# Layer 0's skip products as two row halves: 64-row operands side by side, each half into its own bank

## The chip, the cores and the metric

The kernel runs on the eight cores of one Trainium2 chip, a sample for each core, with no traffic between cores. The metric is the device time of the slowest core in microseconds.

## What is computed

Two layers on `x` of shape (8, 256, 256, 64), each a residual block around a Fourier layer with a 1x1 skip product. The change touches the skip product of layer 0, `X @ W_res`.

```python
def _L0_conv_ref(X, W_res, b_res, fw0, fw1):
    res = X @ W_res + b_res
    X_ft = jnp.fft.rfft2(Xc, s=(r, r), norm='ortho')
    top = jnp.einsum('bixy,ioxy->boxy', X_ft[:, :, :modes, :modes], w0)
    bot = jnp.einsum('bixy,ioxy->boxy', X_ft[:, :, r - modes:, :modes], w1)
    ...
    return jax.nn.silu(Xo + res)

x = x + _L0_conv_ref(_gn(x), L0_conv_W_res, L0_conv_b_res, L0_conv_fw0, L0_conv_fw1)
x = x + _L1_conv_ref(_gn(x), L1_conv_conv, L1_conv_skip_kernel, L1_conv_skip_bias)
```

`_gn` is a group norm over 32 groups, `_L1_conv_ref` a Fourier layer of the same kind with its own skip product and no silu.

## The kernel before

Each core holds its sample as (h, w, c), with h on the 128 partitions in two blocks (hb) and w in eight steps of 32 columns. Five passes follow each other: a first pass over x for statistics and the forward transform, the mixing of layer 0's modes, the pass of layer 0, the mixing of layer 1, and the pass of layer 1.

The pass of layer 0 (`layer0_pass`) works on 64 chunks of 128 x 512 numbers: 128 values of h, 8 values of w, 64 channels. For chunk ch

- TensorE makes the skip product (`skip_product`, L986) into one of four PSUM banks Rp. The stationary operand is `xts`, x in transposed form, which comes from memory in units of two chunks with the channels of an even w on partitions 0 to 63 and those of the odd w beside it on partitions 64 to 127. The moving operand is `Wskip`, 128 x 128, the scaled W_res twice on the diagonal and zeros elsewhere. Four products of 128x128 by 128x128 in fp32 fill the bank;
- TensorE adds the Fourier part (L998): one product in fp16 with the table G16 as stationary and 512 columns of S16 as moving operand. It closes the sum and counts `z_ready`;
- ScalarE takes silu of the bank into `act_out` (L1059, three buffers; counts `out_act`);
- GpSimd adds `act_out` to x in `tiles` (L1093; counts `x1_ready`).

The loop runs over steps t from -8. At step t TensorE issues the sum product of chunk t, then the skip product of chunk t + 3, which waits until the silu of chunk t - 1 has freed the bank; then, where a table says so, S products (L558, from the modes to S16, which ScalarE and VectorE split into fp16 parts), the forward transform over h (L173) of tiles already finished, its turning (L182) and the transform over w (L194). The first four skip products stand at steps -8, -6, -4 and -2, ahead of the S products. L173 and L194 use the array as four tiles of 32 columns, all else in this pass the whole array. VectorE takes the statistics of the new x (L220) in the same steps. SP loads xts units (L366) when `skipped` shows that a unit's place is free, stores and reloads one step of x, and brings the first weights of layer 1.

An fp32 product is issued as two pairs of weight load and product, so the trace has 512 skip instructions of each kind for 256 products.

Of the kernel before, what the change touches and what calls it, by code (L numbers as in the profile page):

```python
# [25 lines left out]
ALU = mybir.AluOpType  # L26
# [3 lines left out]
P = 128  # L30
CORES = 8
H = W = 256
C = 64
G = 32
M = 16
HB = H // P
CH = 512
MW = 32
# [3 lines left out]
SLOTS = 7  # L42
FIRST_SLOTS = 5
FIRST_SLOT = (0, 1, 3, 4, 0, 1, 2, 3)
COLUMNS0 = (4, 5, 6, 7, 3, 0, 1, 2)
# [3 lines left out]
SCH = HB * MW * C // CH  # L49
NCH = MSTEPS * SCH  # L50
HC = NCH // 2
# [10 lines left out]
XC = 2  # L62
XUNITS = NCH // XC
XT = 4
# [66 lines left out]
def program(nc, x, xt, W0, b0, fw, conv, W1, b1, tab_d, tab_f32, tab_g, tab_join0, tab_join1, tab_r, out):  # L131
# [4 lines left out]
    with ctx:  # L136
# [23 lines left out]
        Wskip = keep("Wskip", [P, P])  # L160
# [124 lines left out]
        def wait_past(eng, sem, value):  # L285

            if not (isinstance(value, int) and value <= 0):
                eng.wait_ge(sem, value)
# [577 lines left out]
        def layer0_pass(S16):  # L866
            KR = 33
            K3 = 3 * KR
            AO = 3
            with ExitStack() as c:  # L870
# [6 lines left out]
                def banks(name, count):  # L877
                    return [c.enter_context(nc.psum_tensor(f"{name}{j}_1", [P, CH], F32)) for j in range(count)]

                BR, BF, AHEAD = 4, 2, 4  # L880
                WHOLE = MSTEPS - 3
                ENTRIES = WHOLE + (MSTEPS - WHOLE) * HB
                AHEAD1_AT = (38, 44, NCH, NCH + 1, NCH + 2, NCH + 3)
# [8 lines left out]
                act_out = sb("act_out", [P, AO, CH])  # L892
                Rp, Sp, Fp = banks("Rp", BR), banks("Sp", 2), banks("Fp", BF)
# [4 lines left out]
                x1_ready = sem("x1_ready")  # L898
# [1 line left out]
                skip_in = sem("skip_loaded")  # L900

                def chunk(ch):
                    return tiles[:, ch // SCH % SLOTS, ch // (SCH // HB) % HB, CH * (ch % (SCH // HB)):CH * (ch % (SCH // HB)) + CH]

                def wait_x1(eng, st, blocks=HB):
                    eng.wait_ge(x1_ready, SCH * st + SCH // HB * blocks)
# [28 lines left out]
                @block.sync  # L935
                def _(sp):
                    def next_xt(u):

                        sp.wait_ge(skipped, XC * (u - XT + 1))
                        load_xt(sp, u)  # L940

                    def load_ahead(b):
                        if b < 2:

                            sp.wait_ge(z_ready, HC)
                        elif b < 4:

                            sp.wait_ge(skipped, NCH - XC * XT // 2 * (3 - b))
                        else:
                            sp.wait_ge(z_ready, NCH)  # L950
                        load_weights(sp, 1, b, ahead1[b], ahead1_in[b])

                    def store(st):
                        wait_x1(sp, st)
                        sp.dma_start(x1d[:, MW * st:MW * st + MW, :].rearrange("(b p) w c -> p b w c", b=HB),
                                     tiles[:, SLOT0[st]].rearrange("p b (w c) -> p b w c", c=C)).then_inc(stored[st], 16)

                    def load(st):

                        sp.wait_ge(stored[st - SLOTS], 16)  # L960
                        sp.wait_ge(bn_done, st - SLOTS + 1)
                        sp.wait_ge(f_free, misc.index(("h", st - SLOTS)) + 1)
                        load_x(sp, st)
                    todo = [(XC * (u - XT + 1) - AHEAD + 1, next_xt, u) for u in range(XT, XUNITS)]
                    todo += [(key, load_ahead, b) for b, key in enumerate(AHEAD1_AT)]
                    todo += [(SCH * (st + 1) + 3, store, st) for st in range(MSTEPS - SLOTS)]
                    todo += [(SCH * (st - SLOTS) + 21, load, st) for st in range(SLOTS, MSTEPS)]
                    for _, transfer, i in sorted(todo, key=lambda item: item[0]):
                        transfer(i)

                    load_skip(sp, 1, skip_in)
                    sp.wait_ge(skip_in, SKIP_LOADS)
                    for s in stored:
                        sp.wait_ge(s, 16)

                @block.tensor
                def _(pe):
                    def skip_product(ch):

                        wait_past(pe, out_act, ch - BR + 1)  # L980
                        u = ch // XC
                        if ch % XC == 0:
                            pe.wait_ge(xt_loaded[u % XT], 16 * (u // XT + 1))
                        for i in range(4):
                            wp = 4 * (ch % XC) + i
                            last = nc.tensor.matmul(Rp[ch % BR][:, P * i:P * i + P], xts[:, u % XT, P * wp:P * wp + P], Wskip[:, :],  # L986
                                                    start=i == 0, stop=False)
                        last.then_inc(skipped, 1)

                    for t in STEPS:  # L990

                        if t in (-8, -6, -4, -2):
                            skip_product(t // 2 + AHEAD)
                        if 0 <= t < NCH:
                            if t in S_NEEDED:
                                pe.wait_ge(s_done, S_NEEDED[t])
                            hb, w0 = t // 4 % HB, (MW * COLUMNS0[t // SCH] + 8 * (t % 4)) % (W // 2)
                            nc.tensor.matmul(Rp[t % BR][:, :], G16[0:K3, P * hb:P * hb + P],  # L998
                                             S16[0:K3, t // HC, w0:w0 + 8, :].rearrange("p w c -> p (w c)"),
                                             start=False, stop=True).then_inc(z_ready, 1)  # L1000
                        if AHEAD <= t + AHEAD - 1 < NCH:
                            skip_product(t + AHEAD - 1)
                        if t in S_AT:
                            n = S_AT[t]
                            if n < S_EARLY:
                                pe.wait_ge(q_ready, n * QG // S_EARLY + 1)

                            wait_past(pe, s_done, s_before(n))
                            s_product(s_bank(Sp, Fp, n), Q16, n, 1 - S_OPS[n][0]).then_inc(s_ready, 1)
                        if t in H0_AT:  # L1010
                            m = H0_AT[t]
                            st = misc[m][1]
                            wait_past(pe, f_free, m - BF + 1)
                            if m < BF:

                                pe.wait_ge(s_done, S_EARLY)
                            wait_x1(pe, st, 1)
                            dft_h(tiles[:, SLOT0[st]], Fp[m % BF], 0, 4, (0,))
                        for m in FWD_AT.get(t, []):
                            kind, bank = misc[m][0], Fp[m % BF]  # L1020
                            if misc[m] == ("h", MSTEPS // 2):

                                pe.wait_ge(f_free, m)
                                dft_w(Zbank, Yt, 0, 4, (1,), (1, 0))
                            if kind == "h":
                                wait_x1(pe, misc[m][1])
                                last = dft_h(tiles[:, SLOT0[misc[m][1]]], bank, 0, 4, (1,))
                            else:
                                wait_past(pe, f_free, m - BF + 1)
                                if kind != "t" or misc[m][2] == 0:  # L1030

                                    pe.wait_ge(f_free, m)
                                if kind == "t":
                                    last = turn(bank, Ysb, misc[m][2])
                                elif kind == "w":
                                    last = dft_w(Zbank, Yt, 0, 4, (0,), (1, 0))
                                else:
                                    combine(bank, Zsb, 1, (0, 1))
                                    norm_squares_by_pe(pe, Nbank, norm_sems[1])
                                    last = combine(bank, Zsb, 1, (2, 3))  # L1040
                            last.then_inc(f_ready, 1)
                            if kind == "w":

                                pe.wait_ge(link, JOINED)
                                norm_means_by_pe(pe, Nbank, norm_sems[1])

                    pe.wait_ge(skip_in, SKIP_LOADS)
                    norm_shift_by_pe(pe, Nbank, norm_sems[1])
# [37 lines left out]
                @block.gpsimd  # L1086
                def _(pool):
                    rows_by_pool(pool, Q16, high, third)
                    for ch in range(NCH):
                        if ch % SCH == 0 and ch // SCH >= FIRST_SLOTS:  # L1090
                            pool.wait_ge(x_back[ch // SCH - FIRST_SLOTS], 16)
                        pool.wait_ge(out_act, ch + 1)
                        nc.gpsimd.tensor_tensor(chunk(ch), chunk(ch), act_out[:, ch % AO, :], ALU.add).then_inc(x1_ready, 1)  # L1093

                @block.vector
                def _(v):
# [246 lines left out]
```

## Time and profile before

| | us |
|---|---|
| median of the two runs shown (410.0 and 424.88) | 417.44 |
| the profiled execution's own time | 410.07 |
| its span on the slowest core (core 7) | 408.2 |
| TensorE busy in the span | 317.7 (78%) |
| VectorE, ScalarE, GpSimd busy | 256.8, 216.1, 88.8 |
| skip products, busy in all (L986) | 73.9 |

The busy time of TensorE counts each product to its modelled end, so that products which follow each other overlap in it. The pace is read better from the starts of a timeline than from the busy sum. "PE" are products, "PEld" the weight loads.

### The profile page before, as it was taken

To read this page: it belongs to the slowest core of one execution; us is meant where nothing else is said; L and a number is where in the kernel's file an instruction comes from. 1 tells how busy PE (TensorE), PEld (TensorE's weight loads), DVE (VectorE), ACT (ScalarE), POOL (GpSimd) and SP (SyncE) were. 2 spreads that over 40 slices of the span, in tenths; PEclk is the share of its full clock that TensorE was granted. 3 is DMA by queue.
4 is the path that set the end of the run, shared out by engine and by line. 5 is a ranking of instruction groups with operands and counts; after the bars stand their busy time and mean duration, and the time that the engine had idled before them with its cause. 6 is when DMAs were issued, how large, how long until landed. Compare 5 with 4: busy or idle time off the path is not lost. (4 is left out here: it accounts for less than half of the span.)

```text
span 408.2 us, 9165 instructions; the slowest of 8 cores (396.7 to 408.2 us)
## 1 busy us (share of the span) xinstructions
PE 317.7 (78%) x3636; PEld 231.5 (57%) x3636; DVE 256.8 (63%) x821; ACT 216.1 (53%) x362; POOL 88.8 (22%) x82
## 2 busy tenths in 40 slices
PE   0667778554672688999999999654839999999996
PEld 0113314353561477988787777334527777777773
DVE  0099399560000382267995998973179899987774
ACT  1123325510221564677866545644466899977774
POOL 0000000020000022778887798300020000000000
PEclk9998999957579555999999999898775999999999
DMA  8997999999959511477868844806000384444447
GB/s 202 317 343 234 322 327 349 339 338 323 303 153 283 214 53 51 156 265 252 284 236 298 263 165 156 308 0 230 3 2 0 99 314 208 193 170 196 200 193 289
DMA packets 15103, 88.06 MB, mean 216 GB/s; under 512 B 1780, under 2 KB 2388, under 8 KB 7892
## 3 DMA queue, kind: packets, MB, share of 16 engines
q1 hardware_dynamic: 15060, 87.47, 62.2%
q8 instruction: 29, 0.48, 0.5%
q14 instruction: 14, 0.11, 0.1%
HBM read 68.59 MB, written 18.87 MB: 214 GB/s over the span
## 5 line engine op out<-in xcount | busy, mean ns | idle before, releaser
L1093 POOL TENSOR_TENSOR tiles<-tiles,act_out 128x512 f32<-128x512 f32 x64 | 80.5, 1273 | 29.9 <-ACT act_out L1059 29.4
L986 PE MATMUL Rp<-Wskip,xts 128*128 128x128 f32 x512 | 73.9, 290 | 2.1 <-PEq L587 1.8
L986 PEld LDWEIGHTS Rp<-Wskip,xts 128*128 128x128 f32 x512 | 70.4, 204 | 8.1 <-ACT act_out L1059 3.1
L220 DVE BATCH_NORM_STATS2 bst<-tiles 128x6 f32<-128x64 f32 (+1 forms) x352 | 57.3, 243 | 7.7 <-POOL tiles L1093 7.7
L220 DVE BATCH_NORM_STATS2 rows<-tiles 128x6 f32<-128x256 f32 x128 | 42.2, 411 | 27.0 <-DMA tiles<-in_x 27.0
L1059 ACT ACTIVATE act_out<-Rp,itau 128x512 f32<-128x512 f32 x64 | 43.6, 684 | 21.5 <-PE Rp L998 20.4
L1263 DVE SCALAR_TENSOR_TENSOR Tl<-Tp,q,Th 128x512 f16<-128x512 f32 x64 | 47.3, 742 | 9.9 <-ACT Th L1233 9.9
L173 PE MATMUL Yp<-tiles,tab 128*64 128x512 f32 x128 | 35.1, 700 | 23.1 <-DMA Rt<-in_tab_r 13.3
L573 DVE TENSOR_TENSOR S<-Sp,Sh 99x512 f16<-99x512 f32 (+1 forms) x56 | 38.2, 682 | 21.9 <-ACT Sh L566 21.5
L1233 ACT ACTIVATE Th<-Tp,q 128x512 f16<-128x512 f32 x64 | 43.8, 685 | 13.3 <-PE Tp L1196 12.7
L566 ACT ACTIVATE Sh<-Sp,tab 99x512 f16<-99x512 f32 (+1 forms) x56 | 38.2, 686 | 9.2 <-PE Sp L558 7.3
L633 DVE COPY Ob_m<-Op_m 128x512 f32<-128x512 f32 x8 | 5.5, 692 | 59.6 <-PE Op_m L828 59.6
L1196 PE MATMUL Tp<-tab,tiles 128*128 128x128 f32 x256 | 40.2, 283 | 0.1
L173 PEld LDWEIGHTS Yp<-tiles,tab 128*64 128x64 f32 x128 | 9.8, 158 | 46.8 <-issue 18.3
L460 ACT ACTIVATE xts<-Yp 128x512 f32<-128x512 f32 x16 | 9.6, 598 | 47.1 <-PE Yp L173 47.1
L1196 PEld LDWEIGHTS Tp<-tab,tiles 128*128 128x128 f32 x256 | 31.4, 146 | 3.7 <-DVE Tl L1263 0.5
L558 PE MATMUL Sp<-D,rows 96*99 96x64 f16 (+3 forms) x320 | 26.8, 225 | 6.5 <-DVE rows L539 6.5
L558 PEld LDWEIGHTS Sp<-D,rows 96*99 96x99 f16 (+1 forms) x320 | 25.4, 140 | 9.9 <-DVE rows L539 7.3
L530 POOL COPY rows<-rows 32x528 f16<-32x528 f16 (+1 forms) x6 | 5.3, 904 | 103.2 <-ACT rows L521 103.2
L998 PE MATMUL Rp<-S,G 99*128 99x512 f16 x64 | 25.1, 398 | 1.5 <-DVE S L573 1.5
L758 ACT ACTIVATE rows<-Ob_m 128x512 bf16<-128x512 f32 x16 | 10.1, 631 | 28.2 <-DVE Ob_m L633 27.9
L1208 PE MATMUL Rp<-Th,Whi 128*128 128x512 f16 x64 | 24.5, 383 | 0.1
(179 smaller groups left out, 449.1 us busy)
## 6 DMA issues: line engine op xcount, KB each, us to landing
tiles<-in_x SPq DMA_DIRECT2D x11, 2048.0 KB, 17.5
xts<-in_xt SPq DMA_DIRECT2D x32, 512.0 KB, 4.6
out<-xts SPq DMA_DIRECT2D x10, 1024.0 KB, 4.2
tiles<-in_fw SPq DMA_DIRECT2D x4, 2048.0 KB, 17.0
more_weights_ahead<-in_fw SPq DMA_DIRECT2D x3, 2048.0 KB, 32.8
S<-in_conv SPq DMA_DIRECT2D x6, 1024.0 KB, 6.7
out<-rows SPq DMA_DIRECT2D x4, 1024.0 KB, 3.9
xts<-in_fw SPq DMA_DIRECT2D x1, 2048.0 KB, 15.9
```

The costliest lines, as they stand in the source:

```text
L173: last = nc.tensor.matmul(bank[rows * t:rows * t + rows, :], Fh[:, hb, 0:rows], tile[:, hb].rearrange("p (w c) -> p w c", c=C)[:, wide * j ...
L220: return nc.vector.bn_stats(bst[:, st, g, :], tiles.rearrange("p t b (w c) -> p (t b w) c", c=C)[:, :, 2 * g:2 * g + 2])
L558: last = nc.tensor.matmul(bank[0:K3, width * u:width * u + width], Q16[:, o0 + u].rearrange("p a k -> p (a k)"), D16[:, P * half + w0:P * ...
L566: return nc.scalar.activation(Sh[0:K3, n % 2, :].rearrange("p (w o) -> p w o", o=o), bank[0:K3, :].rearrange("p (o w) -> p w o", o=o), ACT ...
L573: return nc.vector.tensor_tensor(S16[0:K3, half, w0:w0 + width, o0:o0 + o], bank[0:K3, :].rearrange("p (o w) -> p w o", o=o), Sh[0:K3, n % ...
L986: last = nc.tensor.matmul(Rp[ch % BR][:, P * i:P * i + P], xts[:, u % XT, P * wp:P * wp + P], Wskip[:, :], start=i == 0, stop=False)
L998: nc.tensor.matmul(Rp[t % BR][:, :], G16[0:K3, P * hb:P * hb + P], S16[0:K3, t // HC, w0:w0 + 8, :].rearrange("p w c -> p (w c)"), start=F ...
L1059: nc.scalar.activation(act_out[:, ch % AO, :], Rp[ch % BR][:, :], ACT.Silu, scale=itau[:, 0:1])\
L1093: nc.gpsimd.tensor_tensor(chunk(ch), chunk(ch), act_out[:, ch % AO, :], ALU.add).then_inc(x1_ready, 1)
L1196: last = nc.tensor.transpose(Tp[t % BT][:, P * i:P * i + P], tiles[:, SLOT1[st], hb, P * wp:P * wp + P], ident)
L1233: nc.scalar.activation(Th[:, t % NT, :], Tp[t % BT][:, :], ACT.Copy, scale=q[:, 0:1]).then_inc(th_ready, 1)
L1263: nc.vector.scalar_tensor_tensor(out=Tl[:, t % NT, :], in0=Tp[t % BT][:, :], scalar=q[:, 0:1], in1=Th[:, t % NT, :], op0=ALU.mult, op1=ALU ...
```

## The change

A skip block now makes two chunks at once. A chunk no longer holds 8 neighbouring w but the even or the odd ones of 16. For each of 8 pairs of w there are two products: rows 0 to 63 of xts (the even w) with the upper diagonal block of Wskip into the even chunk's bank, and rows 64 to 127 (the odd w) with the lower block into the odd chunk's bank. That is 16 products with a 64-row, 128-column stationary operand and 64 moving columns for two chunks, where there were eight of 128 rows and 128 moving columns. The blocks stand at steps -8 and -4, and from step 4 on at each even step ahead of its sum product; the wait on `out_act` asks for the silu of chunk t - 3. The sum product reads S16, and GpSimd's addition reads and writes tiles, with a stride over every other w.

```diff
-                BR, BF, AHEAD = 4, 2, 4
+                BR, BF = 4, 2
...
                 def chunk(ch):
-                    return tiles[:, ch // SCH % SLOTS, ch // (SCH // HB) % HB, CH * (ch % (SCH // HB)):CH * (ch % (SCH // HB)) + CH]
+                    pair = ch % (SCH // HB) // 2
+                    return tiles[:, ch // SCH % SLOTS, ch // (SCH // HB) % HB, 2 * CH * pair:2 * CH * pair + 2 * CH]\
+                        .rearrange("p (w two c) -> p two w c", two=2, c=C)[:, ch % 2]
...
-                    todo = [(XC * (u - XT + 1) - AHEAD + 1, next_xt, u) for u in range(XT, XUNITS)]
+                    todo = [(XC * (u - XT + 1) - 1, next_xt, u) for u in range(XT, XUNITS)]
...
-                    def skip_product(ch):
-
-                        wait_past(pe, out_act, ch - BR + 1)
-                        u = ch // XC
-                        if ch % XC == 0:
-                            pe.wait_ge(xt_loaded[u % XT], 16 * (u // XT + 1))
-                        for i in range(4):
-                            wp = 4 * (ch % XC) + i
-                            last = nc.tensor.matmul(Rp[ch % BR][:, P * i:P * i + P], xts[:, u % XT, P * wp:P * wp + P], Wskip[:, :],
-                                                    start=i == 0, stop=False)
-                        last.then_inc(skipped, 1)
+                    def skip_products(u):
+
+                        wait_past(pe, out_act, XC * u + 2 - BR)
+                        pe.wait_ge(xt_loaded[u % XT], 16 * (u // XT + 1))
+                        for wp in range(8):
+                            for odd in range(2):
+                                rows = slice(C * odd, C * odd + C)
+                                last = nc.tensor.matmul(Rp[(XC * u + odd) % BR][:, C * wp:C * wp + C],
+                                                        xts[rows, u % XT, P * wp:P * wp + P], Wskip[rows, rows],
+                                                        start=wp == 0, stop=False)
+                                if wp == 7:
+                                    last.then_inc(skipped, 1)
 
                     for t in STEPS:
 
-                        if t in (-8, -6, -4, -2):
-                            skip_product(t // 2 + AHEAD)
+                        if t in (-8, -4):
+                            skip_products(t // 4 + 2)
+                        if 4 <= t < NCH and t % 2 == 0:
+                            skip_products(t // 2)
                         if 0 <= t < NCH:
                             if t in S_NEEDED:
                                 pe.wait_ge(s_done, S_NEEDED[t])
-                            hb, w0 = t // 4 % HB, (MW * COLUMNS0[t // SCH] + 8 * (t % 4)) % (W // 2)
+                            hb, w0 = t // 4 % HB, (MW * COLUMNS0[t // SCH] + 16 * (t % 4 // 2)) % (W // 2)
                             nc.tensor.matmul(Rp[t % BR][:, :], G16[0:K3, P * hb:P * hb + P],
-                                             S16[0:K3, t // HC, w0:w0 + 8, :].rearrange("p w c -> p (w c)"),
+                                             S16[0:K3, t // HC, w0:w0 + 16, :].rearrange("p (w two) c -> p two w c", two=2)[:, t % 2],
                                              start=False, stop=True).then_inc(z_ready, 1)
-                        if AHEAD <= t + AHEAD - 1 < NCH:
-                            skip_product(t + AHEAD - 1)
...
-                        nc.gpsimd.tensor_tensor(chunk(ch), chunk(ch), act_out[:, ch % AO, :], ALU.add).then_inc(x1_ready, 1)
+                        nc.gpsimd.tensor_tensor(chunk(ch), chunk(ch), act_out[:, ch % AO, :].rearrange("p (w c) -> p w c", c=C), ALU.add).then_inc(x1_ready, 1)
```

The order of instructions on TensorE, first at the steps where S products stand between the chunks. Before (L986 is the skip product, L998 the sum product, L558 an S product; names are output<-operands, then the output's size):

```order
L998 MATMUL Rp_1<-S_1,G 128x512
L986 MATMUL Rp_1<-Wskip,xts 128x128 x4
L558 MATMUL Sp_1<-D,rows 99x128 x4
L998 MATMUL Rp_1<-S_1,G 128x512
L986 MATMUL Rp_1<-Wskip,xts 128x128 x4
```

And now (L987 is the skip product, L1003 the sum product; the 16 skip products alternate between the banks of the two chunks):

```order
L987 MATMUL Rp_1<-Wskip,xts 128x64 x16
L1003 MATMUL Rp_1<-S_1,G 128x512
L558 MATMUL Sp_1<-D,rows 99x128 x4
L1003 MATMUL Rp_1<-S_1,G 128x512
L558 MATMUL Sp_1<-D,rows 99x128 x4
```

The skip products of two chunks stand together ahead of the first one's sum, and two S products follow each other with only a sum product between.

Then the late steps without S products, around a transform over h (L173). Before:

```order
L173 MATMUL Fp_1<-tiles,tab 32x512 x4
L998 MATMUL Rp_1<-S_1,G 128x512
L986 MATMUL Rp_1<-Wskip,xts 128x128 x4
L998 MATMUL Rp_1<-S_1,G 128x512
L986 MATMUL Rp_1<-Wskip,xts 128x128 x4
```

And now:

```order
L173 MATMUL Fp_1<-tiles,tab 32x512 x4
L987 MATMUL Rp_1<-Wskip,xts 128x64 x16
L1003 MATMUL Rp_1<-S_1,G 128x512 x2
L987 MATMUL Rp_1<-Wskip,xts 128x64 x16
L1003 MATMUL Rp_1<-S_1,G 128x512 x2
L987 MATMUL Rp_1<-Wskip,xts 128x64 x16
L1003 MATMUL Rp_1<-S_1,G 128x512
L173 MATMUL Fp_1<-tiles,tab 32x512 x4
L1003 MATMUL Rp_1<-S_1,G 128x512
```

A block of 16 stands between two sum products, or directly behind L173; the sum products come in twos. At the pass's start, before:

```order
L986 MATMUL Rp_1<-Wskip,xts 128x128 x4
L558 MATMUL Sp_1<-D,rows 99x64 x16
L986 MATMUL Rp_1<-Wskip,xts 128x128 x4
L558 MATMUL Fp_1<-D,rows 99x64 x16
L986 MATMUL Rp_1<-Wskip,xts 128x128 x4
```

And now:

```order
L987 MATMUL Rp_1<-Wskip,xts 128x64 x16
L558 MATMUL Sp_1<-D,rows 99x64 x16
L558 MATMUL Fp_1<-D,rows 99x64 x16
L987 MATMUL Rp_1<-Wskip,xts 128x64 x16
```

The second chunk's skip products moved ahead of the first S products, and the third's behind the second group.

## Rows read from the trace of the kernel before

**Rows 1.** The cores: span and mean granted clock, and both dies.

```profile
core 1: 396.7 us, clock 0.886
...
core 7: 408.2 us, clock 0.882
die 0 (median of its cores): 402.3 us, clock 0.880
die 1 (median of its cores): 402.9 us, clock 0.881
```

**Rows 2.** Busy time in stretches: length, each engine's busy time and instructions, clock, DMA.

```profile
143.00:158.60 15.60, 12.49 (x96) 12.03 (x96) 11.37 (x21) 8.92 (x13) 2.73 (x3) 0.56 0.20 68
...
165.00:210.00 45.00, 45.00 (x428) 37.47 (x427) 31.04 (x105) 34.88 (x55) 34.40 (x28) 1.00 0.74 258
210.00:255.40 45.40, 45.40 (x359) 34.63 (x360) 38.27 (x229) 26.27 (x39) 38.68 (x32) 1.00 0.62 211
```

**Rows 3.** Waits from 163 to 255 us: total, times, longest.

```profile
DVE S L573 <- ACT Sh L566: 20.4, 13, 9.5
ACT act_out L1059 <- PE Rp L998: 19.0, 28, 2.0
POOL tiles L1093 <- ACT act_out L1059: 18.0, 32, 1.8
...
PEld Rp L986 <- ACT act_out L1059: 1.9, 7, 0.3
```

**Rows 4.** Timeline of TensorE's products, late in the pass: start, us, line.

```profile
247.23 0.38 PE L998 MATMUL Rp<-S,G 99*128 99x512 f16 x1
247.45 1.05 PE L986 MATMUL Rp<-Wskip,xts 128*128 128x128 f32 x8
248.34 0.38 PE L998 MATMUL Rp<-S,G 99*128 99x512 f16 x1
248.56 1.05 PE L986 MATMUL Rp<-Wskip,xts 128*128 128x128 f32 x8
249.45 0.38 PE L998 MATMUL Rp<-S,G 99*128 99x512 f16 x1
...
253.88 0.38 PE L998 MATMUL Rp<-S,G 99*128 99x512 f16 x1
254.19 1.07 PE L173 MATMUL Fp<-tiles,tab 128*32 128x512 f32 x8
255.19 0.60 PE L998 MATMUL Rp<-S,G 99*128 99x512 f16 x2
```

**Rows 5.** The chain that ended last, in layer 1's pass: start, us.

```profile
316.98 0.22 PE Rp L1212 x2
317.20 0.22 PE Rp L1216
317.42 0.34 PE Sp L558 x8
...
370.14 0.44 PE Tp L1196 x4
```

**Rows 6.** Line L986: duration in ns, least/median/most.

```profile
L986 PEld LDWEIGHTS Rp<-Wskip,xts x512: 186/192/337, 143.6 to 253.7; 128*128 128x128 f32 x171
```

**Rows 7.** Line L797: loads of 64 fp32 columns.

```profile
L797 PEld LDWEIGHTS Jp_m<-Ob_m,rows x16: 137/138/138, 120.8 to 121.8; 128*64 128x64 f32 x16
L797 PE MATMUL Jp_m<-Ob_m,rows x16: 219/222/222, 121.0 to 121.9; 128*64 128x64 f32 x16
```

**Rows 8.** Timeline around L797.

```profile
120.99 1.09 PE L797 MATMUL Jp_m<-Ob_m,rows 128*64 128x64 f32 x16
```

**Rows 9.** Timeline of L212, two column halves: products, then loads.

```profile
269.72 1.09 PE L212 MATMUL Fp<-Rt,Xall 128*64 128x128 f32 x16
...
269.72 0.85 PEld L212 LDWEIGHTS Fp<-Rt,Xall 128*64 128x64 f32 x16
```

**Rows 10.** GpSimd's additions: their durations, and the last in the timeline.

```profile
L1093 POOL TENSOR_TENSOR tiles<-tiles,act_out x64: 1262/1272/1365, 160.0 to 257.8; 128x512 f32<-128x512 f32 x64
...
252.85 6.22 POOL L1093 TENSOR_TENSOR tiles<-tiles,act_out 128x512 f32<-128x512 f32 x5 [0.40 <-ACT act_out L1059]
```

**Rows 11.** Timeline of TensorE's products at the pass's start.

```profile
145.76 1.60 PE L558 MATMUL Sp<-D,rows 96*99 96x64 f16 x16 [1.04 <-DVE rows L539]
147.17 2.06 PE L986 MATMUL Rp<-Wskip,xts 128*128 128x128 f32 x8
149.09 1.59 PE L558 MATMUL Fp<-D,rows 96*99 96x64 f16 x16
...
155.56 1.56 PE L558 MATMUL Fp<-D,rows 96*99 96x64 f16 x16
```

**Rows 12.** DMA issues: KB each, us from issue to landing.

```profile
xts<-in_xt SPq DMA_DIRECT2D x32, 512.0 KB, 4.6
```

## The prediction

> **What bounds the kernel now.** I read the cores first: all eight lie within 396.7 to 408.2 us and both dies show a clock of 0.88, so this execution is undisturbed [rows 1]. Its own time is 410.07 us, 1.9 us more than the slowest span. My sum is made against that 410.07; the two runs shown are 410.0 and 424.88 (median 417.44), so the profile stands for the lower one.
>
> Next the table of stretches, cut at the stages of the program [rows 2]. The layer-0 pass, which the change touches, runs from 143 to 255.4 us. Between 165 and 255.4 us TensorE is busy in all of its 45.00 and 45.40 us at a granted clock of 1.00 (the 2.4 GHz level), while GpSimd fills 76% and 85%, VectorE and ScalarE less. The waits in that stretch say the same [rows 3]: ScalarE's silu waits for TensorE's sum (19.0 us), GpSimd for the silu (18.0 us), VectorE for ScalarE. TensorE's side waits for ScalarE only 1.9 us in 7 times. So a microsecond on TensorE here is a microsecond of the kernel.
>
> What TensorE does is in the timeline of four steps [rows 4]: a sum product (L998) at 247.23, eight skip instructions from 247.45, the next sum at 248.34. A skip product in fp32 is two instruction pairs, so eight instructions are four 128x128 products, 0.89 us a chunk. 64 chunks are 57 us of TensorE at full clock: the largest single item.
>
> **What one skip instruction waits for.** 0.89 us over 8 is 0.111 us each. The moving side of 128 columns would explain this: the turning products L1196 also move 128 fp32 columns, and four take 0.44 us in the chain, 0.110 each [rows 5], as long as 256 fp16 columns of L1212 (two in 0.22 us): an fp32 instruction passes its columns twice. But the load side explains it as well. One skip load takes 192 ns in the median [rows 6]; a load of 64 fp32 columns takes 138 ns [rows 7]. 64 columns more cost 54 ns, so 128 columns occupy the load path for about 0.107 us. Where both sides are halved (L797, loads of 64 and products of 64 columns), 16 pairs take 1.09 us with a tail of 0.22, 0.058 each [rows 8]. Where only the moving side is small, the load decides: L558 loads 93 fp16 columns and moves 64 in that stretch, and eight take 0.34 us, 0.043 each [rows 5], which is about 93 columns at one per 2.4 GHz cycle (0.039), not 64 (0.027). So loads and products now take turns at being hidden behind each other, and both are full.
>
> **What the change does to them.** The stationary side is the transposed input (xts), the moving side Wskip. The old Wskip had 128 columns, half of them zero blocks; the new product moves 64 columns. The stationary operand still has 128 columns, now 64 rows high, and there are twice as many: 16 loads and 16 products a chunk, in two row halves. Moving work per half: 64 columns, about 0.055 us. Load work per half: 128 columns, 0.111 us. Even if the two halves load fully side by side, two chunks need 16 rounds of 0.111 us, 1.78 us, exactly what they need today (2 x 0.89). The halved side was not alone in setting the pace.
>
> Do the halves load side by side? No row of before has row halves. The nearest is L212, with two column halves: 16 loads and 16 products of 128 moving columns in 1.09 us with a tail of 0.27 [rows 9], so 0.10 to 0.11 for each pair of halves; they do run side by side. I take the same for row halves. The bounds are one after the other (32 x 0.111 = 3.55 us for two chunks) and, below, a load that takes half the time since it has half the rows (16 x 0.058 = 0.93 us).
>
> One rule of the Trainium skill bears on the lower bound. "TensorE: Matmul & The Clock Gate", LDWEIGHTS (loading the stationary operand), says that a load's time goes by its columns and that the number of rows does not matter. By it the round stays at 0.111 and the sum below stands; loads here of 64 and 128 columns (138 and 192 ns) agree, loads of fewer rows no run shows.
>
> **What it adds: changes of the array's form.** Today the form changes only around L173, L194 (32-column tiles). Its price stands in the timeline [rows 4]: from a sum product to a skip product 0.22 us (248.34 to 248.56), from a sum product to L173 0.31 us (253.88 to 254.19), so 0.09 to 0.10 us for emptying the array. L173's eight instructions are two rounds of twice 512 columns, four times the 0.213 us that 512 fp16 columns take (0.22 in [rows 5]), 0.85; they start at 254.19 and the next sum at 255.19, 1.00 later, so the way back costs 0.10 plus some 0.03 to 0.05 of a load that nothing hides. In the new order a block of two chunks stands alone between such products of the full array (order rows above), so it has a change on each side: 0.10 in, 16 x 0.111, a last product of 0.05, 0.10 out and 0.01 of uncovered load, 2.04 us against 1.78 today. I take +0.25 us.
>
> There are 32 blocks. Thirty of them lie at steps 4 to 62: 30 x 0.25 = +7.5 us. Seven of these follow directly behind L173 of an odd step (13, 21, ... 61), where the array changes form anyway: -0.7. The skip product now waits for the silu of three chunks earlier, which is over by then, where it waited for the one just issued: the 1.9 us of waits [rows 3] go. At the end GpSimd runs late today (five adds in a row from 252.85, the last over at 259.1, 3.65 us after the last sum [rows 10]); with more room per chunk it is about 0.3 us less late.
>
> The first two blocks run at half clock (0.56 in [rows 2]). Today PE is free until 145.76 and then runs S products and three skip groups without a gap to 157.1 [rows 11]. New: first block 143.6 to 147.4 (16 x 0.213 and the edges), four S products of 0.7 to 150.5 (the second pair needs rows ready at 149.04), second block to 154.4, four S products to 157.2. Sum: +0.1 to +0.3, taken as 0.3. The skip products of the first four chunks thus move past S products and not past the wait.
>
> What else is moved: the xt loads on SP fire when a pair is used up, as before, and land before the pair's turn comes round: 4.6 us each [rows 12] against six to eight steps of 1.1 us or more; in SP's queue one xt load changes places with the store of x1, and the weights ahead keep theirs but for one xt load. Queued behind the wait in a block on TensorE are the two sums and the S product, and ScalarE and GpSimd wait for these; sums now come in twos with 2.3 us between, GpSimd's two adds take 2.54 us (1272 ns each [rows 10]) against 2.48 of the shortest pair of steps, so it stays just level. Its operands become 8 runs of 64; I cost that at nothing, and the sum product's strided moving side too, as L173 streams runs of 32 at full rate.
>
> Sum: 7.5 - 0.7 - 1.9 - 0.3 + 0.3 = +4.9 us: **415.0 us** against 410.07, 1.2% longer. A kernel of this noise shows only some 2% as different from no change.
>
> **Rivals.**
> 1. The halves load one after the other. Block 0.10 + 3.55 + 0.16 = 3.81 us, +2.03 each; x30 = +61, with the cold blocks (+6.8) and the small gains (-2.9) +65: 475 us. It decides as soon as the round exceeds about 0.13 us (+0.3 us a block, +9 us). For it: one load path for the array could be shared. Against: L212 and L173's tiles load side by side. Chance 0.14.
> 2. In a row half the load is not hidden behind the half's own product. Round 0.107 + 0.053 + 0.005 = 0.165; block +1.1, x30 = +33, cold +3.4, less 2.9: 443 us. Against: in the column halves the next load starts while the product runs [rows 9]. Chance 0.08.
> 3. Faster: half-height loads take half the time. Block 1.19 us, -0.59 x30 = -18, with the waits -20; but then GpSimd sets the pace (64 x 1.272 = 81.4 us of a stage of 99), which leaves about -15: 395 us. Chance 0.08. "TensorEngine Tiling (Array Packing)" of the Trainium skill, Theoretical Speedup, promises up to 2x for a contraction of 64 or less; applied to the whole skip product that is this rival. The rows above give that factor to the moving side alone.
> 4. GpSimd's adds get longer by their 8 runs. From 1.6 us each (64 x 1.6 = 102 us) they set the stage; 420 to 430 us. Against: the innermost run stays contiguous. Chance 0.04.
>
> **How the numbers follow.** The forecast's case (side by side, load-bound) has 0.62, the four rivals 0.14, 0.08, 0.08, 0.04, the rest (S products that wait when two follow each other closely, a clock that rises later) 0.04. Its own range is 411 to 420: each block between +0.15 and +0.40 us. The range over cases leaves out rival 1 and most of rival 3: 404 to 445. Within the forecast's case 418.2 (2%) is passed in about one of eight. Faster by over 2%: 0.09. Within 2%: 0.57. Slower: 0.34.
>
> **What would show it.** In the new profile skip loads of still about 190 ns, in blocks of 32 loads; from the sum before a block to the sum behind it about 2.25 us (3.9 or 4.0 for rival 1, 3.1 for rival 2, 1.4 for rival 3); products of some 220 ns; 0.31 us from a full-array fp16 product to the block; TensorE still at 100% from 165 to 260 us and the last sum about 5 us later than 255.42; no wait of TensorE's side for the silu; adds of 1.27 us. I am wrong if the round is not 0.111 us, or if TensorE stops being the engine that is waited for.

## The result and the profile after

The changed kernel takes 431.87 us in the median (427.5 to 438.57), the kernel before 409.78 us. The ratio is 1.052, with a 95% interval of 1.048 to 1.056: 5% slower, 22 us, where 415.0 us (1.2% longer) had been forecast. The new time lies inside the stated range of 404 to 445 us and on its slow side, but more than four times the forecast +4.9 us was lost. The ratio compares executions in which both dies agree in time and clock; the profiled one of the changed kernel (431.16 us) is not among them, as one die is 1.0% longer than the other, but cores at clocks down to 0.823 occur in those as well, and its stages are read core by core below.

The cores of the changed kernel differ somewhat more than those of before (13.6 us against 11.5), and their clock does too [rows 1]:

```profile
core 0: 418.7 us, clock 0.855
core 1: 426.2 us, clock 0.831
core 2: 429.3 us, clock 0.816
...
core 7: 419.2 us, clock 0.858
```

The longest spans belong to the lowest clocks. What the skip block itself does is seen best late in the pass, at full clock. The timeline of TensorE's products on core 2 (start, us, line; L987 is the skip product, L1003 the sum), which answers to [rows 4]:

```profile
265.84 2.00 PE L987 MATMUL Rp<-Wskip,xts 64*128 64x64 f32 x32
267.78 0.61 PE L1003 MATMUL Rp<-S,G 99*128 99x512 f16 x2
268.31 2.00 PE L987 MATMUL Rp<-Wskip,xts 64*128 64x64 f32 x32
270.25 0.61 PE L1003 MATMUL Rp<-S,G 99*128 99x512 f16 x2
270.78 2.00 PE L987 MATMUL Rp<-Wskip,xts 64*128 64x64 f32 x32
272.72 0.39 PE L1003 MATMUL Rp<-S,G 99*128 99x512 f16 x1
```

A block starts at 268.31 and its sum follows at 270.25, 1.94 us later. From the second of the two sums to the next block (about 270.47 to 270.78) it is 0.31 us. Two chunks need 268.31 to 270.78, 2.47 us, where two steps of before need 2 x 1.11 = 2.22 us [rows 4]. That is the +0.25 us of the forecast. The loads of L987 answer to [rows 6] (ns, least/median/most):

```profile
L987 PEld LDWEIGHTS Rp<-Wskip,xts x1024: 182/188/335, 141.4 to 279.5; 64*128 64x128 f32 x171
L987 PE MATMUL Rp<-Wskip,xts x1024: 272/272/473, 141.4 to 279.6; 64*128 64x64 f32 x171
```

A load of 64 rows takes as long as one of 128 rows (188 against 192 ns). The loads of a block on their own:

```profile
227.27 1.86 PEld L987 LDWEIGHTS Rp<-Wskip,xts 64*128 64x128 f32 x32 [0.84 <-ACT act_out L1062]
```

Less the last load's 0.19 us, the 32 loads start within 1.67 us. In twos that is 15 steps of 0.111 us: the two halves load side by side.

The loss is earlier. The stretches of core 2 (length; busy time of PE, PEld, DVE, ACT and POOL; then the granted clock), which answer to [rows 2]:

```profile
156.60:165.00 8.40, 8.30 (x60) 6.23 (x60) 0.69 (x1) 4.68 (x8) 6.33 (x6) 0.50 0.18 64
165.00:185.00 20.00, 20.00 (x164) 16.43 (x164) 4.16 (x7) 8.06 (x13) 8.04 (x7) 0.50 0.37 117
185.00:205.00 20.00, 20.00 (x156) 16.21 (x154) 9.39 (x34) 7.29 (x12) 8.13 (x7) 0.50 0.41 147
205.00:210.00 5.00, 5.00 (x32) 2.51 (x32) 1.47 (x5) 2.28 (x4) 1.51 (x2) 0.53 0.31 108
210.00:230.00 20.00, 19.91 (x264) 14.85 (x264) 15.70 (x58) 13.25 (x23) 13.57 (x11) 1.00 0.65 239
```

From 165 to 205 us TensorE is busy without a gap, and yet its clock stays at 0.50, the 1.2 GHz level. Before, the same stretch ran at 1.00 [rows 2]. It is so on every core: over 170 to 180 us all eight cores of the kernel before read 1.00 and all eight of the changed kernel 0.50. Core 2, before and after:

```profile
170.00:180.00 10.00, 10.00 (x103) 7.99 (x102) 5.78 (x16) 7.64 (x13) 7.62 (x6) 1.00 0.74 245
170.00:180.00 10.00, 10.00 (x89) 9.20 (x88) 2.77 (x4) 3.76 (x7) 4.54 (x4) 0.50 0.25 92
```

The blocks then take nearly twice as long:

```profile
170.39 3.68 PE L987 MATMUL Rp<-Wskip,xts 64*128 64x64 f32 x32
174.01 0.61 PE L1003 MATMUL Rp<-S,G 99*128 99x512 f16 x1
...
176.29 3.68 PE L987 MATMUL Rp<-Wskip,xts 64*128 64x64 f32 x32
```

The block takes 3.62 us here (170.39 to 174.01) in place of 1.94, and the pair with its two sum products and the S products between them 5.90 (170.39 to 176.29). The other cores get the clock earlier. Cores 0 and 7 in order:

```profile
170.00:180.00 10.00, 10.00 (x90) 9.11 (x90) 2.77 (x4) 5.00 (x8) 5.01 (x4) 0.50 0.31 107
180.00:190.00 10.00, 10.00 (x108) 6.62 (x106) 3.40 (x11) 5.14 (x9) 4.30 (x4) 0.77 0.76 273
...
180.00:190.00 10.00, 10.00 (x138) 8.06 (x135) 5.71 (x21) 6.60 (x11) 5.71 (x5) 0.96 0.82 329
```

A mean of 0.77 over 180 to 190 puts core 0's rise near 184.6 (0.54 of the slice at full clock); 0.96 puts core 7's near 180.8; 0.53 over 205 to 210 puts core 2's near 209.7. In the kernel before, core 7 had it at 165 and core 2 at 161.3. What TensorE did just ahead of these rises is a transform over h (L173), on core 2 and on core 7:

```profile
206.48 1.93 PE L173 MATMUL Fp<-tiles,tab 128*32 128x512 f32 x8
178.16 1.93 PE L173 MATMUL Fp<-tiles,tab 128*32 128x512 f32 x8
```

It is the same on the other six: each of the eight rises (180.7 to 209.7 us) comes some 2 to 3 us behind the start of such a transform, on cores 0 and 7 of the first one, on cores 3 to 6 of the second, on cores 1 and 2 of the third.

So on core 2 some 48 us pass at half clock in place of full (161.3 to 209.7), which is 24 us of work. From its first to its last sum product it now takes 123.4 us (156.6 to 280.0), where it took 96.3 before (156.6 to 253.0): 27 us, the clock's 24 and 3 more. The other cores' stages grew by 14 to 27 us. The same estimate (half of the time that was added at 0.50 behind the first sum product) gives the clock 10 us on cores 0 and 7 and 14 to 23 on the others, and leaves 3 to 4 us on every core, which are the form changes less what the new order saves. Behind its last sum product core 2 took 149.6 us in this execution and 154.8 in the one of before, so that its whole span grew by 22 us (407.5 to 429.3) and not by 27.

### The profile page after: what moved, and what is told of

Read it like the earlier page. It is cut to its first block and busy times, and to the rows that moved or that the text cites. A ratio compares the mean times of both kernels' runs of the same rounds, so it can differ in the third digit from the quotient of the medians.

```text
span 429.3 us, 10189 instructions; the slowest of 8 cores (415.7 to 429.3 us)
## 1 busy us (share of the span) xinstructions
PE 348.3 (81%) x4148; PEld 247.8 (58%) x4148; DVE 258.0 (60%) x821; ACT 214.3 (50%) x362; POOL 88.5 (21%) x82
## 5 line engine op out<-in xcount | busy, mean ns | idle before, releaser
L1096 POOL TENSOR_TENSOR tiles<-tiles,act_out 128x512 f32<-128x512 f32 x64 | 80.2, 1272 | 56.7 <-ACT act_out L1062 56.4
L987 PEld LDWEIGHTS Rp<-Wskip,xts 64*128 64x128 f32 x1024 | 76.2, 232 | 14.9 <-issue 7.7
L987 PE MATMUL Rp<-Wskip,xts 64*128 64x64 f32 x1024 | 81.0, 321 | 1.9 <-PEq L587 1.8
L1062 ACT ACTIVATE act_out<-Rp,itau 128x512 f32<-128x512 f32 x64 | 42.4, 685 | 61.0 <-PE Rp L1003 60.7
L173 PE MATMUL Yp<-tiles,tab 128*64 128x512 f32 x128 | 35.6, 708 | 22.2 <-DMA Rt<-in_tab_r 12.1
L558 PEld LDWEIGHTS Sp<-D,rows 96*99 96x99 f16 (+1 forms) x320 | 30.2, 163 | 13.6 <-DVE rows L539 6.1
L173 PEld LDWEIGHTS Yp<-tiles,tab 128*64 128x64 f32 x128 | 10.0, 161 | 46.2 <-issue 18.6
L558 PE MATMUL Sp<-D,rows 96*99 96x64 f16 (+3 forms) x320 | 31.3, 246 | 5.6 <-DVE rows L539 5.5
L1003 PE MATMUL Rp<-S,G 99*128 99x512 f16 x64 | 26.7, 458 | 1.6 <-DVE S L573 1.6
L1215 PE MATMUL Rp<-G,S 93*128 93x256 f16 x128 | 24.6, 273 | 0.0
```

Source lines behind the costliest of these rows:

```text
L173: last = nc.tensor.matmul(bank[rows * t:rows * t + rows, :], Fh[:, hb, 0:rows], tile[:, hb].rearrange("p (w c) -> p w c", c=C)[:, wide * j ...
L558: last = nc.tensor.matmul(bank[0:K3, width * u:width * u + width], Q16[:, o0 + u].rearrange("p a k -> p (a k)"), D16[:, P * half + w0:P * ...
L987: last = nc.tensor.matmul(Rp[(XC * u + odd) % BR][:, C * wp:C * wp + C], xts[rows, u % XT, P * wp:P * wp + P], Wskip[rows, rows], start=wp ...
L1062: nc.scalar.activation(act_out[:, ch % AO, :], Rp[ch % BR][:, :], ACT.Silu, scale=itau[:, 0:1])\
L1215: nc.tensor.matmul(z[:, H * i:H * i + H], S16[0:K3, ch // HC, w0:w0 + 2, :].rearrange("p w c -> p (w c)"), G16[0:K3, :], start=False, stop ...
```

## The experiments

Theory A: the halved moving side makes the early blocks too thin for the clock to rise, so TensorE stays at 1.2 GHz for up to 45 us more; on top of this come the changes of the array's form, 0.25 us a block. Rivals: the new order and its waits (B); row halves as such, or the changes of form, hold the clock down or cost more than counted.

### The old products in the new order

```diff
-                        for wp in range(8):
-                            for odd in range(2):
+                        for ch in (XC * u, XC * u + 1):
+                            for i in range(4):
+                                wp = 4 * (ch % XC) + i
+                                last = nc.tensor.matmul(Rp[ch % BR][:, P * i:P * i + P], xts[:, u % XT, P * wp:P * wp + P], Wskip[:, :],
+                                                        start=i == 0, stop=False)
```

> The old skip products (128-row operand, 128 moving columns, whole array) in the new order: two chunks in a block at steps -8, -4 and each even step from 4, with the new wait and the new SP order. Theory A (the new order costs nothing; the loss is the late rise of TensorE's clock plus the changes of form): 407 to 411 us, ratio to before 0.995 to 1.003, clock at 2.4 GHz from about 157 to 166 us on every core, first to last sum product 96 us. Theory B (the loss comes from the pairing of the chunks and what waits for it): 418 us or more, with the clock rising late here too.

Measured: 409.91 us beside 409.72 us of the kernel before, ratio 0.998 (0.995 to 1.001). Its slowest core, core 0, stands at 1.00 from 165 us on:

```profile
145.00:155.00 10.00, 6.60 (x86) 6.18 (x85) 9.44 (x17) 6.18 (x10) 2.51 (x3) 0.94 0.33 105
155.00:165.00 10.00, 9.08 (x77) 7.97 (x78) 1.61 (x4) 6.33 (x11) 8.05 (x7) 0.83 0.23 68
165.00:175.00 10.00, 10.00 (x107) 7.98 (x105) 4.86 (x10) 7.21 (x13) 7.36 (x7) 1.00 0.74 227
```

The pairing of the chunks, the new waits, the doubled S products and SP's new order cost nothing in sum. Theory B falls. The strided sum product and addition, which this run lacks, take the same time in the changed kernel as before (0.38 to 0.39 us, and 1272 ns), so the loss lies in the skip products. The first line will matter below: with two chunks in a block the clock is already at 0.94 over 145 to 155 us, where all eight cores of the kernel before stand at 0.50.

### Row halves that move 128 columns

Wskip gets 192 columns (weights, zeros, weights). Each product moves 128 of them onto a footprint that two neighbouring products share; the second adds zeros where the first has its values. The result stays the same, and the array streams twice as much.

```diff
-                                last = nc.tensor.matmul(Rp[(XC * u + odd) % BR][:, C * wp:C * wp + C],
-                                                        xts[rows, u % XT, P * wp:P * wp + P], Wskip[rows, rows],
+                                at, half = C * (wp - wp % 2), C * (wp % 2)
+                                last = nc.tensor.matmul(Rp[(XC * u + odd) % BR][:, at:at + P],
+                                                        xts[rows, u % XT, P * wp:P * wp + P], Wskip[rows, half:half + P],
```

> The changed kernel with row halves, but each product moves 128 columns, 64 of weights and 64 of zeros, onto a footprint of 128 columns that two neighbouring products share; loads, number of instructions, form changes and order as in the change. Theory A (the clock rises late because the blocks stream half the columns per time): the clock rises at 157 to 170 us on all cores, blocks still 1.93 to 2.0 us at full clock, time 413 to 418 us, though the products do more. Theory B (64-row halves as such, or the changes of form, keep the clock down): clock as late as in the change, 181 to 210 us, time 431 us. Theory C (the load is not what bounds): the block gets longer than 2.0 us.

Measured: 416.22 us, ratio 1.015 (1.009 to 1.022). With twice the moving columns, and the same loads, number of instructions and form changes, it is about 15 us faster than the change (1.052 less 1.015). Stretches of core 7, its slowest:

```profile
155.00:165.00 10.00, 7.92 (x64) 5.90 (x66) 2.08 (x4) 5.42 (x9) 5.84 (x5) 0.66 0.15 52
165.00:175.00 10.00, 10.00 (x150) 8.13 (x148) 4.19 (x7) 6.90 (x13) 7.52 (x7) 1.00 0.44 124
```

Its timeline at full clock (L988 is the skip product here, L1004 the sum):

```profile
219.17 2.06 PE L988 MATMUL Rp<-Wskip,xts 64*128 64x128 f32 x32
221.16 0.39 PE L1004 MATMUL Rp<-S,G 99*128 99x512 f16 x1
```

The clock is up at 165 us at the latest, on all eight cores, with row halves and with all the changes of form. And the block takes 1.99 us, 0.05 more than with 64 moving columns: no more than the longer stream of the last product, an estimate (64 columns more, 0.05), so nothing per round. The moving side costs nothing here even at its old size, and halving it could win nothing. Nor is it the number of instructions that sets the pace: here it is 0.061 us for each load and product (1.94 over 32), and L558's pass at 0.043 [rows 5]. This run holds both findings: the load sets the pace, and with more streamed columns at the same pace the clock came up early.

### All 128 rows, 64 columns

```diff
-                                                        xts[rows, u % XT, P * wp:P * wp + P], Wskip[rows, rows],
+                                                        xts[:, u % XT, P * wp:P * wp + P], Wskip[:, rows],
```

> The order and the chunks of the change, but each product takes all 128 rows of the operand with 64 moving columns of Wskip (half of its rows zeros): no row halves, so no change of form, and 32 loads in one row group. It prices loads one after the other. Theory A: 32 loads at 0.111 us, 3.55 us a block at full clock, twice that at half clock; sum to block 0.22 us as in the kernel before; clock late, since as few columns move per time as in the change; 480 to 510 us. Rival: if the load were not the bound, the block would take 32 x 0.055 = 1.8 us and the time would be near 410.

Measured: 490.64 us in the profiled execution, 509.2 in the only other one. The timeline on core 4, late in the pass:

```profile
289.98 0.39 PE L1003 MATMUL Rp<-S,G 99*128 99x512 f16 x1
290.21 3.68 PE L987 MATMUL Rp<-Wskip,xts 128*128 128x64 f32 x32
293.73 0.60 PE L1003 MATMUL Rp<-S,G 99*128 99x512 f16 x2
```

And its stretches earlier on the same core:

```profile
175.00:185.00 10.00, 10.00 (x56) 9.34 (x56) 1.38 (x2) 2.50 (x4) 2.50 (x2) 0.50 0.16 52
185.00:205.00 20.00, 20.00 (x117) 18.13 (x115) 3.08 (x5) 6.35 (x10) 5.92 (x5) 0.50 0.22 63
```

32 loads in one row group take 3.52 us, 0.110 each: that is what row halves save by loading side by side, and the forecast had put it at 3.55 us in rival 1. From the sum to the block it is 0.23 us, not 0.31: without row halves there is no change of form. And the clock stays at 0.50 here too, with all 128 rows at work and TensorE busy throughout. So it is not the 64-row form that keeps it down; common to this kernel and the change is that few columns move while loads set the pace. The rise comes at 204 to 218 us here, on all eight cores behind the start of a transform over h again.

### The first five pairs whole, and its mirror

`skip_products(u)` takes the old products (and the old split of w) for u < 5, row halves for the 27 later pairs; the mirror swaps the two.

```diff
+                        if u < WHOLE_PAIRS:
+                            for ch in (XC * u, XC * u + 1):
...
+                        else:
+                            for wp in range(8):
```

> The changed kernel, but the first five pairs of chunks (0 to 9) use the old products and the old split of w; the 27 later pairs use row halves. Theory A (the late rise is made by the first blocks, and a risen clock stays): the clock rises at 157 to 170 us on all cores and stays up to about 260 us; time 414 to 418 us, 0.24 us for each of 27 blocks. Theory B (the row halves cannot hold the clock either, or cost more than their changes of form): clock down again within the pass, or 425 us and more.

Measured: 413.16 us, ratio 1.010 (1.005 to 1.015).

> The mirror of the run with five whole pairs: here the first five pairs (chunks 0 to 9) use row halves and the 27 later ones the old products, all in the new order. Theory A (blocks of row halves do not bring the clock up, whole products do): the clock is at 1.2 GHz through all five pairs and rises within about 7 us behind them, on all cores alike, some 174 to 185 us; the tenth sum product 23.3 us after the first as in the change (15.8 before); time 417 to 421 us with next to no form changes, so most of the change's loss is here with 5 of 32 blocks. Rival (the loss lies in the form changes of all blocks): 411 us or less.

Measured: 420.71 us beside 412.66 us, ratio 1.020 (1.015 to 1.024). Stretches of core 2, the slowest with the first five pairs whole:

```profile
165.00:175.00 10.00, 10.00 (x125) 8.44 (x123) 4.76 (x7) 7.61 (x14) 8.52 (x7) 1.00 0.52 156
210.00:250.00 40.00, 40.00 (x500) 28.36 (x500) 32.81 (x183) 21.03 (x32) 31.59 (x26) 1.00 0.65 221
```

And of core 4, the slowest of the mirror:

```profile
165.00:175.00 10.00, 10.00 (x91) 9.10 (x89) 2.77 (x4) 5.00 (x8) 5.16 (x5) 0.50 0.31 107
175.00:185.00 10.00, 10.00 (x76) 8.20 (x75) 2.08 (x3) 4.38 (x8) 3.77 (x3) 0.61 0.34 86
185.00:205.00 20.00, 20.00 (x183) 16.06 (x182) 15.17 (x55) 14.64 (x26) 14.43 (x12) 1.00 0.83 272
```

With five pairs whole the clock rises early (all eight cores are at 1.00 from 165 us) and stays at 1.00 though 27 blocks of row halves follow. The same steps 10 to 19 ran at 0.50 on core 2 of the change. So these blocks, with the transforms over h between them, do not lose a clock that is up; how long the blocks alone would hold it is not shown. In the mirror all eight cores are at 0.50 from 150 to 175 us, and their clocks rise at 176.5 to 182.7 us, each within the first whole block or right behind it and ahead of the first transform over h. On core 4 (L992 is the whole block, L1016 the sum):

```profile
178.34 3.76 PE L992 MATMUL Rp<-Wskip,xts 128*128 128x128 f32 x16
181.89 0.63 PE L1016 MATMUL Rp<-S,G 99*128 99x512 f16 x1
182.32 0.70 PE L558 MATMUL Sp<-D,rows 96*99 96x64 f16 x8
182.96 1.07 PE L173 MATMUL Fp<-tiles,tab 128*32 128x512 f32 x8
```

This block still takes 3.55 us, twice the 1.78 of full clock; L173's eight at 182.96 take 1.07 us, their full-clock time. Five of 32 pairs as row halves cost 8 us, twenty-seven others 4 us. The expectation of 23.3 us from the first sum product to the one behind the sixth block is met too (158.8 to 181.9 on core 4, 23.1). The two losses do not add up to the change's 22 us, since in the change the blocks behind the fifth pair go on at half clock (on core 2 up to step 19), while in the mirror whole products follow at once.

### Filling the start with products of zeros

If streamed columns bring the clock up, useless ones might raise it sooner than in the kernel before, which on core 7 runs from about 145 to 165 us at half clock. Behind each of the eight early S products, two (or four) fp16 products of 256 zero columns go into a bank that is cleared later or only gets zeros added. The base is the old products in the new order, and for the last run the kernel before. TensorE also waits for VectorE to clear the zeros, which makes its idle time ahead of the first skip product 2.06 us in place of 1.78.

```diff
                             s_product(s_bank(Sp, Fp, n), Q16, n, 1 - S_OPS[n][0]).then_inc(s_ready, 1)
+                            if n < S_EARLY:
+                                for _ in range(FILL):
+                                    nc.tensor.matmul(Rp[3][:, 0:2 * P], G16[0:96, 0:P], none[0:96, :], start=n < FILL_NEW, stop=n < FILL_NEW)
```

> The old products in the new order, and behind each of the eight early S products two useless fp16 products of 256 columns with a moving operand of zeros into the bank Rp3 (cleared later or added as zeros). A trial for a faster kernel. Theory A: the clock is up during most of 147 to 165 us and the path to the first sum product is then ScalarE and VectorE, so the first 16 chunks start some 2 to 4 us earlier: 405 to 408 us. If zeros or this density are not enough: the filler's own 8 x 0.43 us at half clock is added, 411 to 413 us.

Measured: 410.87 us beside 412.66 us of the kernel before, ratio 0.995 (0.991 to 0.998). Its slowest core, core 4:

```profile
145.00:155.00 10.00, 9.52 (x69) 8.84 (x68) 7.83 (x16) 4.79 (x8) 2.73 (x3) 0.51 0.17 54
155.00:165.00 10.00, 8.28 (x59) 6.31 (x59) 2.58 (x4) 5.10 (x8) 4.47 (x4) 0.67 0.17 54
```

> As the run with two fillers, with four behind each early S product. Theory A: the clock stays up from about 147 us on; 405 to 408 us. If the clock does not follow: 8 x 0.85 us at half clock more, 414 to 417 us.

Measured: 411.31 us beside the same 412.66, ratio 0.997 (0.994 to 1.000). Its slowest core is core 1:

```profile
145.00:155.00 10.00, 6.41 (x76) 5.92 (x75) 8.27 (x17) 6.27 (x10) 2.73 (x3) 0.99 0.17 54
155.00:165.00 10.00, 8.22 (x77) 7.08 (x76) 4.31 (x8) 5.97 (x9) 3.64 (x3) 0.86 0.14 54
```

> The kernel before with two fillers behind each early S product. Theory A: 406 to 409 us, somewhat less gain than in the new order, since its four separate skip groups are spread more thinly; if the clock does not follow, 412 to 413 us.

Measured: 410.94 us beside the same 412.66, ratio 0.997 (0.993 to 1.000).

The lines of the slowest cores do not show alone what the zeros did: 0.99 and 0.86 with four fillers and 0.51 and 0.67 with two stand beside 0.94 and 0.83 without any in the same order. All eight cores together do. Over 150 to 155 us their mean is 0.50 in the kernel before and 0.83 with two fillers in it, and in the new order 0.69 without fillers and 0.97 with four. So the zeros raise the clock there, and so does the pairing of the chunks.

The gain is 1 to 2 us against the kernel before and not 3 to 6. In the new order part of it may be the order's, which alone read 0.998 (0.995 to 1.001). In the kernel before, where the zeros are all that was added, their gain of 0.3% is at the edge of what the interval can tell. The three versions with fillers do not differ beyond their intervals. That so little comes of the clock has its reason in the same lines: with the clock up TensorE is busy for only 6.41 of 10 us (6.60 without fillers in the same order), and most of the rest waits for the rows and S parts that ScalarE and VectorE make.

## Why the prediction was wrong

**Held.** The round: two loads side by side in 0.111 us, block 1.93 to 1.94 us at full clock. The lower bound (a half-high load in half the time) and rival 1 (one after the other) were rightly refused: the load of 64 rows takes 188 ns, and in sequence 32 loads take 3.52 us. Rival 2 falls too, since the block is 16 rounds of 0.111 and not of 0.165 us long. The change of form: 0.31 us from sum to block, 2.47 us a pair against 2.22. "TensorEngine Tiling (Array Packing)" of the Trainium skill, Key Properties, says that a change of tiling mode drains the engine; the 0.31 us against 0.22 (and 0.23 in the run with all rows) agree. GpSimd's additions stayed at 1272 ns with 8 runs of 64, so rival 4 did not come. The sum of these terms was +4.9 us; the run with wide moving operands, in which the clock was put right, shows 1.015, 6.3 us (3.6 to 8.9), and 32 x 0.05 = 1.6 us of that are its own longer blocks.

**Failed.** The step of the sum that says "Thirty of them lie at steps 4 to 62: 30 x 0.25 = +7.5 us". It took all thirty at the clock of the kernel before, 1.00 from 165 us on [rows 2]. In the change, cores ran their first four to eight of these blocks at 0.50, a block in 3.62 us and the first pairs with their S products in 5.90 each. The forecast treated the clock as a property of the stretch; it is one of the work. It had named "a clock that rises later" only among the remaining 0.04, with no price, although its own argument had just shown that the new block streams half the columns in the same time. Had it asked what a pair costs at half clock, [rows 11] had the answer: a skip group of eight takes about 1.84 us there, twice the 0.89. Two lines of the same view show it:

```profile
150.50 2.06 PE L986 MATMUL Rp<-Wskip,xts 128*128 128x128 f32 x8
152.34 1.56 PE L558 MATMUL Sp<-D,rows 96*99 96x64 f16 x16
```

What the runs put in its place: of 22 us, the form changes are 4 to 6 us (ratios 1.010 with 27 blocks, 1.015 with 32), the late clock is the rest, 16 to 18 us. The cores' stages say much the same (10 to 24 us of clock, 3 to 4 of the rest).

**Luck.** That 431.87 us lies inside 404 to 445 owes nothing to the mechanism. The forecast's own case ended at 420, and the room above it stood there for rivals 2 and 4 (443 us, 420 to 430 us), neither of which came.

**Missed in small.** The products' records were expected at some 220 ns and are 272; a record's length did not tell the pace, the starts did. The 1.9 us of waits for ScalarE's silu, which the sum took off, did not go: the loads before a block show 5.0 us of them on core 2 (6 times), and 5.9 in the run with the old products in the new order. The late blocks keep their 2.47 us all the same, and TensorE's products are busy for 19.91 of the 20 us from 210 to 230, so that the wait lies under the sum products. GpSimd's last addition ends 3.45 us behind the last sum on core 2 (280.95 + 2.48 against 279.98), 0.2 us less than before.

**Open.** How the clock is granted was not measured beyond this: which activity raised it and which did not. That every rise of the changed kernel follows a transform over h, whose products stream 512 columns each, points at streamed columns once more, but no run takes these transforms away. Why cores 0 and 7 rose behind the first of them, while core 2 passed two (at 181.10 and 189.60) and rose only behind the third, was not settled.

## What to carry to other kernels

Before halving what a product moves, look at its loads: where load and product take the same time, the load is the bound as soon as the product shrinks, and a row half loads as many columns as a full-height operand. A TensorE that is busy without a gap is no promise of its full clock: a change that thins out the products at the start of a phase can hold the whole phase at 1.2 GHz, so price the first blocks at both levels of the clock. And a form of the array used in small blocks between others pays about 0.1 us each way (here 0.25 us for a pair of chunks in all).

## What the runs showed of the hardware

- TensorE without an idle gap for 40 us (165 to 205, core 2) stayed at 1.2 GHz. "TensorE: Matmul & The Clock Gate" of the Trainium skill, Part 1, ties the clock to how busy the engine has been; here busy records alone did not bring it up.
- Zeros were enough to bring it up: 64 more zero columns a product in row halves brought the rise from 181 to 210 us back to 165 or earlier, with the same number of instructions and loads.
- Loads of 64 rows in the two row halves run side by side (32 in 1.94 us); loads of 128 rows run one behind the other (32 in 3.52 us). Each takes the same 188 to 192 ns as a record.
- Once up, the clock stayed at 1.00 under the thin blocks and the transforms over h between them (165 to 250 us, with the last 27 pairs as row halves), in steps that ran at 0.50 where it had not come up before (core 2 of the change, to 209.7 us).
- Two chunks in one block, 16 skip instructions in a row in place of eight and eight, brought the clock to a mean of 0.69 over 150 to 155 us, where it was 0.50 on all eight cores.
